# Four stages of a graph and expert network put into one interleaved program

### What is the reference?

```python
x = x + L0_gnn(layernorm(x), adj, ...)           # aggregate by adj, 128 -> 512 -> 128 with SiLU
x = x + L0_ffn(layernorm(x), ..., edge_index)    # below
x = x + L1_gnn(layernorm(x), adj, W, a)          # below
x = x + L1_ffn(layernorm(x), ...)                # 8 experts, softmax gate, the best two

def L0_ffn(x, ...):                              # edge attention, then 4 experts
    h = (x @ W_gat).reshape(M, HEADS, NUM_EXPERTS)
    e = leaky_relu(a_src[src] + a_dst[dst])      # for each edge and head
    alpha = softmax of e over the edges into dst
    agg = segment_sum(h[src] * alpha, dst) + b_gat
    scores = layernorm(agg).reshape(M, HEADS, NUM_EXPERTS).mean(1)
    w, topk_i = softmax of the best two scores
    return sum over experts: g * (gelu(x @ W1 + b1) @ W2 + b2)   # 128 -> 256 -> 128

def L1_gnn(x, adj, W, a):                        # dense attention in each graph
    h = x @ W
    e = leaky_relu(h @ (a1 + a2))
    att = softmax(where(adj > 0, e, NEG))
    return elu(att @ h)
```

### What does the change do?

Edge attention keeps only its head (`edge_tables`: node table, self and hub edges, windows past the first of a tile). The blocks of edge attention, the four experts, dense attention and the eight experts become one function, `layers`. Its step i handles four blocks of edge attention, the four experts of group i - 4, dense attention of groups i - 4 and i - 5 (its first and its second half) and the eight experts of group i - 6. The order on each engine is written out.

Other parts of it:

- The turned x of the first graph layer goes to DRAM (`xt_all`) and is loaded by group; that of the second stays in two buffers.
- The turned one-hot is no longer made by TensorE and ScalarE: the window of targets is broadcast to all partitions by DMA, and VectorE compares it with the node's number.
- Gates are computed by four groups (edge attention) or by one (the last experts), with `rank` in place of `top_two`.
- PSUM: the experts have two banks for the hidden layer in place of four; one bank serves six steps of dense attention.
- An expert's output is added to x itself, the bias last.

```diff
+            pool.sem_inc(xt_free, 1)
+            with pool.Fori(0, groups) as g:
+                pool.wait_ge(xt_ready, g + 1)
+                pool.dma_start(xt_all[bass.ds(g, 1), :, :].rearrange("o p c -> p (o c)"), flat(xt[:, :, :]))\
+                    .then_inc(xt_stored, 16)
+                pool.wait_ge(xt_stored, 16 * g + 16)
+                pool.sem_inc(xt_free, 1)
...
+                act.wait_ge(xt_free, g + 1)
                 act.activation(flat(xt[:, :, :]), b_xt[:, :], ACT.Copy).then_inc(xt_ready, 1)
-                act.activation(flat(xt_keep[:, bass.ds(g * TB, TB), :]), b_xt[:, :], ACT.Copy).then_inc(xt_kept, 1)
...
-            def turn_one_hots(k, done):
-                for c in range(GC):
-                    mm = pe.matmul(b_t[c // 4][:, P * (c % 4):P * (c % 4) + P], oh[:, k % 2, c, :], ident_b[:, :],
-                                   start=True, stop=True)
-                mm.then_inc(done, 1)
...
+def layers(nc, adj, sorted_dst, first, table, xt_all, w, keep, out):
...
+    units = []
+    for i in range(LAST):
+        units += [(0, i - 4, e) for e in range(E0) if 0 <= i - 4 < groups]
+        units += [(1, i - 6, e) for e in range(E1) if 0 <= i - 6 < groups]
...
+            def look_up(b):
+                pe.wait_ge(oh_ready, b + 1)
+                for c in range(GC):
+                    mm = pe.matmul(b_att[b % 2][:, LOOK * c:LOOK * c + LOOK],
+                                   oht[:, b % 2, :].rearrange("p (n c) -> p c n", c=GC)[:, c, :],
+                                   far_parts[:, b, :, :].rearrange("p a h -> p (a h)"), start=True, stop=True)
+                mm.then_inc(look_done, 1)
...
+            def up(u):
...
+                for c in range(HK):
+                    if place[u] > 0:
+
+                        last = units[place[u] - 1]
+                        pe.wait_ge(hid_ready[last[0]], HK * (nth(last) - 1) + c + 1)
+                    pe.matmul(b_z[c][:, :], w1[n][:, e, P * c:P * c + P], flat(xin[n][g % 2][:, :, :]),
+                              start=True, stop=True).then_inc(z_done[n], 1)
+
+            def down(u):
+                n, g, e = u
+                k = place[u] % 2
+                pe.wait_ge(hid_ready[n], HK * nth(u))
+                if place[u] > 1:
+                    last = units[place[u] - 2]
+                    pe.wait_ge(y_added[last[0]], nth(last))
...
+            for i in range(-1, LAST):
+                b, m, t, f = 4 * i + 2, i - 4, i - 5, i - 6
...
+                expert(0, m, 0)
+                apply_att(t)
+                expert(0, m, 1)
+                turn_gates(0, m)
+                attend(b)
+                expert(0, m, 2)
+                bias(0, m)
+
+                expert(0, m, 3)
+                expert(1, f, 0)
+                attend(b + 1)
+                expert(1, f, 1)
+                turn_gates(1, f)
+
+                expert(1, f, 2)
+                turn_x2(t)
+                expert(1, f, 3)
+                logits(t)
+                attend(b + 2)
+                expert(1, f, 4)
+                turn_x(m)
+                bias(1, f)
+
+                expert(1, f, 5)
+                project(m)
+                expert(1, f, 6)
+                attend(b + 3)
+                expert(1, f, 7)
+                turn_att(m)
...
+            def hots(b):
+                one_hots(v, oh[:, b % 2, :, :], iota_b, low[:, b, :])
+                v.wait_ge(wide_in[b % 2], 16 * (b // 2) + 16)
+                v.tensor_scalar(oht[:, b % 2, :], wide[:, b % 2, :], node_no[:, b:b + 1], None, ALU.is_equal)\
+                    .then_inc(oh_ready, 1)
...
+            for i in range(-1, LAST):
+                b, m, t, f = 4 * i + 2, i - 4, i - 5, i - 6
+                quad = i % QUAD == QUAD - 1 and 0 <= i < groups
...
+                attend(b)
+                expert(0, m, 0)
+                elu(t)
+                expert(0, m, 1)
+                choose(f)
+                expert(0, m, 2)
+
+                attend(b + 1)
+                expert(0, m, 3)
+                bias(0, m)
+                norm2(t)
+                expert(1, f, 0)
+                expert(1, f, 1)
+
+                attend(b + 2)
+                norm(m)
+                expert(1, f, 2)
+                shift(t)
+                expert(1, f, 3)
+                if quad:
+                    scores(i // QUAD)
+                expert(1, f, 4)
+
+                attend(b + 3)
+                expert(1, f, 5)
+                weigh(m)
+                expert(1, f, 6)
+                expert(1, f, 7)
+                bias(1, f)
+                if quad:
+                    two_best(i // QUAD)
```

More of the change, by code:

```diff
@@ L840, in edge_attention @@
         left = s.sb("left", [P, GC, ROW])
-        parts = s.sb("parts", [P, 2, GC, PARTS, ROW], BF16)
+        parts = s.sb("parts", [P, GC, PARTS, ROW], BF16)
         added = s.sb("added", [P, ROW])
         more_count = s.sb("more_count", [P, 1])
[L845 to L851, removed]
+        b_d = s.bank("b_d")
+        b_s = s.bank("b_s")
         b_t = [s.bank(f"b_t{k}") for k in range(3)]
@@ L951, in _ @@
             pool.sem_inc(turn, 1)
[L952 to L958, removed]
         @block.tensor
@@ L1027, in _ @@
                 act.wait_ge(more_turned, g + 1)
[L1028 to L1036, removed]
+                for q in range(3):
+                    ins = act.activation(oht[:, 4 * q:min(4 * q + 4, GC), :].rearrange("p c n -> p (c n)"),
+                                         b_t[q][:, 0:P * min(4, GC - 4 * q)], ACT.Copy)
+                ins.then_inc(more_oht, 1)
         @block.vector
@@ new lines, in layers, with nth @@
+def layers(nc, adj, sorted_dst, first, table, xt_all, w, keep, out):
+    x, idx, low, acc, far_parts = keep["x"], keep["idx"], keep["low"], keep["acc"], keep["far"]
+    tiles = x.shape[1]
+    groups = tiles // TB
+    n_edges = sorted_dst.shape[0] - GROUP
+    EXP = [a.shape[0] for a in w["W1"]]
+    H = w["W1"][0].shape[2]
+    HK = H // P
+    E0, E1 = EXP
+    N = TB * P
+    LOOK = PARTS * HEADS
+    SUM = PARTS * ROW
+    QUAD = 4
+    QT = QUAD * TB
+    LAST = groups + 6
+    units = []
+    for i in range(LAST):
+        units += [(0, i - 4, e) for e in range(E0) if 0 <= i - 4 < groups]
+        units += [(1, i - 6, e) for e in range(E1) if 0 <= i - 6 < groups]
+    place = {u: n for n, u in enumerate(units)}
+    def nth(u):
+        return u[1] * EXP[u[0]] + u[2] + 1
+    with Scope(nc, "lay") as s:
+        ident = s.sb("ident", [P, P])
+        iota_b = s.sb("iota_b", [P, P], BF16)
+        node_no = s.sb("node_no", [P, tiles])
+        mask = s.sb("mask", [P, 2, E1, E1])
+        wide = s.sb("wide", [P, 2, GROUP], U16)
+        got = s.sb("got", [P, RING, GC, TAB])
+        oh = s.sb("oh", [P, 2, GC, P], BF16)
+        oht = s.sb("oht", [P, 2, GROUP], BF16)
+        look = s.sb("look", [P, GC, HEADS])
+        msg = s.sb("msg", [P, GC, ROW])
+        left = s.sb("left", [P, GC, ROW])
+        parts = s.sb("parts", [P, 2, GC, PARTS, ROW], BF16)
+        added = s.sb("added", [P, ROW])
+        b_gat = s.sb("b_gat", [P, HC])
+        gamma = s.sb("gamma", [P, HC])
+        beta = s.sb("beta", [P, HC])
+        rden = s.sb("rden", [P, QT, HEADS])
+        agg = s.sb("agg", [P, QT, HC])
+        sqr = s.sb("sqr", [P, QT, HC])
+        small = s.sb("small", [P, QT])
+        small2 = s.sb("small2", [P, QT])
+        rs = s.sb("rs", [P, QT])
+        score = s.sb("score", [P, QT, E0])
+        beat = s.sb("beat", [P, QT * E0 * E0])
+        tie = s.sb("tie", [P, QT * E0 * E0])
+        ranks = s.sb("ranks", [P, QT, E0])
+        w1 = [s.sb(f"w1_{n}", [P, EXP[n], H]) for n in range(2)]
+        w2 = [s.sb(f"w2_{n}", [P, EXP[n] * HK, P]) for n in range(2)]
+        b1 = [s.sb(f"b1_{n}", [P, EXP[n] * HK]) for n in range(2)]
+        b2 = [s.sb(f"b2_{n}", [EXP[n], P]) for n in range(2)]
+        xin = [[s.sb(f"xin{n}_{k}", [P, TB, P]) for k in range(2)] for n in range(2)]
+        gates = [s.sb(f"gates{n}", [P, tiles, EXP[n]]) for n in range(2)]
+        gate_t = [s.sb(f"gate_t{n}", [EXP[n], N]) for n in range(2)]
+        hid = [s.sb(f"hid{k}", [P, HK, N]) for k in range(2)]
+        adj_sb = s.sb("adj", [P, TB, P])
@@ L1299, in dense_attention, with of, has, has_block @@
+        shifted = s.sem("shifted")
+        prob_exp = s.sem("prob_exp")
+        stored = s.sem("stored")
         block = s.block()
         av = adj.rearrange("t n m -> n t m")
+        ov = out.rearrange("t n d -> n t d")
+        def of(g):
+            return slice(g * TB, g * TB + TB)
+        def has(g):
+            return 0 <= g < groups
+        def has_block(b):
+            return 0 <= b < tiles
+        def after(eng, sem, n):
+            if n > 0:
+                eng.wait_ge(sem, n)
@@ new lines, in _ @@
+            for i in range(-1, LAST + 1):
+                for k in range(4):
+                    b = 4 * i + k + 5
+                    if 2 <= b < tiles:
+                        window(b)
```

(208 more changed lines are left out.)

765 lines of the change are left out of this document (300 added, 465 removed).

### What does the profiler show before the change?

How to read it: one execution, slowest core, us unless ns; L and a number is a source line. 1 busy time by engine, 2 the same in 40 slices (tenths; PEclk the granted TensorE clock), 3 DMA queues, 4 the chain that set the end, 5 groups by cost and what they waited for, 6 DMA issues and landing times. The chain is left out here.

```text
span 6899.3 us, 61923 instructions
## 1 busy us (share of the span) xinstructions
PE 2818.3 (41%) x16169; PEld 2074.7 (30%) x16170; DVE 3326.1 (48%) x9671; ACT 1668.9 (24%) x2845; POOL 1128.6 (16%) x1228
## 2 busy tenths in 40 slices
PE   0012135545555011111111111899322222699999
PEld 0011113333333011111111111666222222477776
DVE  9999975555555322222222224333454454433333
ACT  0011114545445000000000000344211111244443
POOL 0000000000000455555555553000000000000000
PEclk9965566666666555555555555999555555899999
DMA  0000011111111100000000000000000000000000
GB/s 24 0 0 0 0 48 43 40 50 40 47 43 34 17 7 7 7 7 7 7 7 8 7 7 5 6 0 0 12 8 8 9 8 6 17 9 8 9 9 9
DMA packets 187010, 100.75 MB, mean 15 GB/s; under 512 B 81340, under 2 KB 169048, under 8 KB 186456
## 3 DMA queue, kind: packets, MB, share of 16 engines
q1 hardware_dynamic: 149816, 85.99, 4.7%
q0 software_dynamic: 37152, 14.34, 2.2%
HBM read 87.11 MB, written 13.11 MB: 15 GB/s over the span
## 5 line engine op out<-in xcount | busy, mean ns | idle before, releaser
L936 POOL DMA_INDIRECT att_got<-node_table,edge_idx x1152 | 1091.3, 947 | 842.4 <-DVE att_parts L1104 494.8
L1522 PEld LDWEIGHTS moe_b_y<-moe_w,moe_hid 128*128 128x128 f32 x6144 | 731.0, 192 | 130.2 <-issue 122.5
L1511 PE MATMUL moe_b_z<-keep_xt,moe_w 128*128 x1536 | 727.9, 596 | 75.0 <-DMA moe_b2r<-in_L_ffn_b 75.0
L1559 ACT ACTIVATE moe_hid<-moe_b_z,moe_b1c 128x512 f32<-128x512 f32 x768 | 527.8, 687 | 898.1 <-PE moe_b_z L1511 875.0
L1522 PE MATMUL moe_b_y<-moe_w,moe_hid 128*128 128x128 f32 x6144 | 744.2, 276 | 0.0
L1094 DVE TENSOR_REDUCE att_look<-att_b_d 128x36 f32<-128x108 f32 x129 | 34.9, 271 | 1368.4 <-PE att_b_d L966 1225.1
L1595 DVE SCALAR_TENSOR_TENSOR moe_acc<-moe_b_y,moe_gate,moe_acc 128x128 f32<-128x128 f32 x1280 | 360.3, 344 | 684.5 <-PE moe_b_y L1522 684.5
L1021 ACT ACTIVATE att_ones_of<-att_b_t 128x512 bf16<-128x512 f32 (+1 forms) x390 | 163.1, 490 | 1831.7 <-remote 1370.0
L966 PE MATMUL att_b_d<-att_far_parts,att_ones_of 128*128 x1170 | 52.7, 174 | 1051.5 <-ACT att_ones_of L1021 980.0
L280 PE MATMUL sort_bank<-sort_ident,sort_keys 128*128 128x128 f32 x448 | 101.4, 419 | 808.8 <-DVE sort_keys L133 808.8
L132 DVE TENSOR_TENSOR sort_keys<-sort_keys 128x1024 f32<-128x1024 f32 (+1 forms) x280 | 409.0, 1461 | 8.8
(11 more groups left out here) (314 smaller groups left out, 4704.7 us busy)
## 6 DMA issues: line engine op xcount, KB each, us to landing
gin_wide<-sorted_dst SPq DMA_DIRECT2D x128, 288.0 KB, 3.5
att_got<-node_table,edge_idx POOLq DMA_INDIRECT x1152
gin_adj<-in_adj SPq DMA_DIRECT2D x32, 256.0 KB, 2.9
keep_x<-in_x SPq DMA_DIRECT2D x32, 256.0 KB, 3.2
gat_adj<-in_adj SPq DMA_DIRECT2D x32, 256.0 KB, 2.8
out<-keep_x SPq DMA_DIRECT2D x32, 256.0 KB, 2.3
sort_src<-in_L_ffn_edge_index SPq DMA_DIRECT2D x1, 2048.0 KB, 7.9
sort_dst<-in_L_ffn_edge_index SPq DMA_DIRECT2D x1, 2048.0 KB, 12.3
```

The lines of the kernel that those rows point to most:

```text
L936: pool.indirect_dma_start(out=got[:, k, c, :], out_offset=None, in_=table, in_offset=bass.IndirectOffsetOnAxis(ap=which[:, c:c + 1].bitcas ...
L1511: pe.matmul(b_z[n % 4][:, :], w1[:, e, P * c:P * c + P], flat(xt_keep[:, bass.ds(g * TB, TB), :]), start=True, stop=True)\
L1522: mm = pe.matmul(b_y[e % 2][:, P * j:P * j + P], hid[e % 2][:, c, P * j:P * j + P], w2[:, e * HK + c, :], start=(c == 0), stop=(c == HK - 1))
L1559: act.activation(hid[e % 2][:, c, :], b_z[n % 4][:, :], ACT.Gelu, bias=b1c[:, n:n + 1]).then_inc(hid_ready, 1)
```

### How long did it take before?

| | |
|---|---|
| time, median of 3 | 6904.5 us (6900.35 to 6907.39) |
| the profiled execution's own time | 6901.08 us |
| its span in the profile | 6899.3 us |
| TensorE (PE) busy | 2818.3 us (41%) |
| VectorE (DVE) busy | 3326.1 us (48%) |
| ScalarE (ACT) busy | 1668.9 us (24%) |
| GpSimd (POOL) busy | 1128.6 us (16%) |
| TensorE's granted clock, mean | 0.668 |

### What happened to the run time?

Run time went down by 26.5%.

The kernel after takes 5066.6 us (median of 8 runs, 5057.8 to 5089.8) against 6902.0 us before (8 runs, 6900.0 to 6907.4): a ratio of 0.7346, 95% interval 0.7332 to 0.7360. The forecast was 4860 us with a range of 4600 to 5300. The profiled execution took 5066.62 us, its span is 5064.9 us.

A forecast was written before the change was run, and what follows sets the result against it. TensorE and VectorE, about 1790 us each, were to bound the interleaved part: 32 x 70 + 205 + 75 = 2520 us in place of 4559. So 6904.5 - 4559 + 2520 = 4866, about 4860 us, range 4600 to 5300.

The forecast's parts named there:

- The fullest engine: Interleaved stages behind 2340 us: their time goes by TensorE and VectorE, about 1790 us each, 32 groups of 56 us.
- the two expert stages whole: TensorE's sum: the experts enter with 534 and 1049 us, toward about 1790 us.
- the compare: Edge attention on VectorE: 128 transposed one-hots of 1152 columns, made by compare at 1 us each.
- The loss by the fixed order: Interleaved groups: two equally full engines in one order, with two banks between them, take about 70 us, not 56.
- GpSimd's 1440 us of gathers: Edge attention: nine gathers a block, 128 x 11.3 = 1440 us, under both TensorE and VectorE.
- The start: First 17 or so blocks of edge attention, without expert work beside them: 12 us each, 205 us.
- The sum: Interleaved part: 32 x 70 + 205 + 75 (partly filled groups) = 2520 us, against 4559.
- The first graph layer: One ScalarE copy fewer in each of its groups changes under 20 us.
- The rival, engines taking turns at 7180 us: Interleaved stages: fixed order makes a group cost its four stages in turn, 7180 us with ramps; slower had chance 0.02.
- The halving: TensorE's attention work at full clock: dense 284 to 142 us, edge 275 less 144 of dropped turns to 66.

### Why was the prediction right?

- **The main cause of the 1835 us is the overlap of stages whose engines idled.** Edge attention kept TensorE busy 275 of 1922 us and dense attention 284 of 983 us, with waits in between. With edge attention put back ahead of everything and the rest interleaved, the kernel took 5813 us, 1078 us less than before (6891 us): the experts and dense attention together took 1697 us in place of 2566 us, a gain of 869 us, with VectorE busy 1082 us in place of 1075. The other 209 us of the 1078 lie in edge attention itself. Laying edge attention beside the rest gave some 750 us more (5813 to 5067 us). Overlap is thus some 1620 of the 1835 us.
- **The changed work is about a tenth.** The one-hot made by a compare on VectorE, and not by a matmul and a copy, took 180 us off the kernel before when it was put in alone (6891 to 6711 us).
- **The fullest engine, forecast at 56 us a group (four tiles) for both TensorE and VectorE, was sized well for a TensorE at full clock.** That clock was not granted: behind 2340 us TensorE was busy 2047 us, not 1790, at a mean clock of 0.83. With the gathers issued in shorter runs (below) it was busy 1787 us, at 0.90. That this meets the forecast so closely is in part luck: the sum took the two expert stages whole (534 and 1049 us) and not their busy time (512 and 974 us), 98 us too much. VectorE was busy 1740 us of the forecast 1790: the compare cost 0.51 us where I had put 1 us. With eight of nine gathers left out a full group took 60 us; the experts and dense attention without edge attention took 51 us with TensorE busy 97% at clock 1.00.
- **The loss by the fixed order was forecast at 14 us a group and is about 4 us** (60 us, measured with eight of nine gathers left out, against 56 us of work). Here I was too pessimistic: the 12 experts of a group go through two banks, and that is enough.
- **What made a group long is a hold-up of TensorE by long runs of gathers: 17 us a group.** A group took 78 us, not 70. While GpSimd issued nine gathers in a row (11 us), TensorE fell to a matmul each 0.7 to 1.4 us from the seventh microsecond on or a little later, in one such place ScalarE started 7.7 us after TensorE's result was there, and the granted clock fell to 0.50 behind it (0.86 over the full groups). With the same nine gathers broken by a wait after the fifth and the ninth, the kernel took 4604 us, some 450 us less (0.669 of the time before, beside 0.735), at a group of 61 us and clock 0.97. The step of the prediction that failed is thus the one that laid GpSimd's 1440 us of gathers under the two fuller engines: I counted gathers as load on GpSimd alone, with no effect on other engines. The two errors partly offset each other: the order was put 10 us a group too high and the hold-up 17 us too low, which leaves 8 us. That the forecast time came so near is in this part luck.
- **The hint was in the profile before.** ScalarE's copies in edge attention waited 1370 us for a releaser that the page does not name. Its trace, around two blocks:

```profile
3299.08 1.14 PE L980 MATMUL att_b_t<-att_ident_b,att_ones_of 128*128 128x128 bf16 x9 [1.43 <-DVE att_ones_of L1089]
...
3309.89 0.95 POOL L936 DMA_INDIRECT att_got<-node_table,edge_idx  x1 [0.30 <-issue]
...
3314.29 1.25 ACT L1021 ACTIVATE att_ones_of<-att_b_t 128x512 bf16<-128x512 f32 x3 [21.48 <-remote]
```

ScalarE needs only TensorE's turn, done at 3300.2, and starts at 3314.3, 3.4 us behind the last of 18 gathers. I had read the 15.2 us of a block as a chain of dependent steps; this place shows that the chain was not the whole of it. Whether shorter runs of gathers would have made the kernel before faster was not tried.
- **The start was longer than forecast:** edge attention without experts beside it took 280 us, not 205. A block alone takes 13.7 us and not 12, and in one place VectorE stood still for 37 us (to 2402), although TensorE had finished the look-up that it waits for at 2368; GpSimd issued gathers without a break until 2396. VectorE also waits there for the gathered rows, and which of the two came late is not shown. With eight of nine gathers left out the first expert started at 2450 in place of 2621, but with all nine in shorter runs it started at 2610: a block then took 15 us, because VectorE waited some 10 us of each for the gathers' landing. Shorter runs thus gave next to nothing where edge attention ran alone.
- **The sum:** 32 x 70 + 205 + 75 = 2520 us was forecast for the interleaved part, 2725 us measured: 75 us more at the start, and some 130 us in all else, where 8 us on each of the 26 full groups are 208 us and the partly filled groups came out shorter. The first graph layer gave nothing to be seen; 20 us were the bound.
- **The rival, engines taking turns at 7180 us, did not come up:** TensorE is busy 84% of the full groups.

### What carries over to other kernels?

Stages that idle different engines gain from being written as one program even with a fixed order: add up busy time by engine, halve TensorE's where its clock was 0.5, and take the fullest; the order itself cost 4 us on 56 here. The halving came true only once nothing held TensorE up: 1787 us of it, against 2047 us with the hold-ups. Before trusting "issue" or an unnamed releaser as part of a chain, look at what GpSimd issues at that time. Runs of nine gathers held up TensorE; the same gathers with a wait for their landing after the fifth and the ninth took some 450 us off. Three waits gave 100 us less than two, because GpSimd then became the limit.

### What did the runs show of the hardware?

- A run of nine gathers (128 rows of 96 bytes each, one issued each 1.25 us) left TensorE undisturbed for its first 7 to 11 us in the group from 3560 to 3640; then matmuls start 0.7 to 1.4 us apart and ScalarE starts late on their results, until 1 to 2 us behind the last gather. In runs of at most five or three this is nearly gone (5.9 and 5.2 us of such waits before the experts' second matmul in 800 us, against 82.1). Which path is blocked stays open: VectorE and GpSimd go on, and the matmuls held are of several kinds (experts, gates, look-up).
- It is not the loading of code, as far as the trace shows. The interleaved program is written out without loops, and the instruction queues moved 2.51 MB in place of 0.42 MB; but from 3572 to 3580, within a hold-up, the DMA list of the kernel after has no packet of theirs:

```profile
q0 software_dynamic: 161, 0.06, 7.8%
```

  The same code written out, with eight of nine gathers left out, has no TensorE wait marked "issue" from 2800 to 3600.

  The Trainium skill ("Runtime: NRT & Kernel Launch", section "Instruction fetch mechanics") says that code streams in blocks of 16 KiB and that crossing into a new one is mostly hidden. The trace agrees in both: 100 packets with 1.64 MB on the larger instruction queue, and groups without gathers at 97% of TensorE. The other instruction queue's packets are half that size (106 with 0.87 MB).
- GpSimd's wait for the landing of a run of gathers took 1.9 us in the mean (193.0 us in 102 waits from 3200 to 4000 with two waits a block, 277.9 us in 150 with three), 3.8 us at most; without a wait the gap between two gathers is 0.3 us. The Trainium skill ("DMA: Bandwidth & Descriptors", section "Anatomy of one DMA — SWDGE (gpsimd) path") puts the fixed part of a DMA on this path at about 2.0 us; the trace agrees in size.
- 126 broadcast loads of 288 KB beside the experts cost some 100 us in all (5066.6 to 4965.2 us, one run), with the DMA engines busy only 15% of the time. What of it is a wait for a window and what is disturbance was not told apart.
